# Cross-attention and mixture FFN on eight cores: Q ahead of the scale's spread and a smaller first key part, last value products token-wise with O turned beside them

## The chip, the cores and the metric

The kernel runs on the 8 NeuronCores of one Trainium2 chip, one batch element on each; the cores do not talk to each other. The metric is the device time of the slowest core in microseconds. Three runs of the kernel before gave 49.93, 49.96 and 50.12 us, median 49.96.

## What is computed

Each core has 256 tokens `x` (256 x 128) and a context of 512 rows (512 x 128). All is float32.

```python
qh = (layernorm(x) @ Wq.T)   # 16 heads of 8 columns, times D ** -0.5
kh = (ctx @ Wk.T)
vh = (ctx @ Wv.T)
attn = softmax(qh @ kh.T, axis=2)              # over the 256 queries, not over the keys
attn = attn / sum(attn, axis=-1)               # then normalised over the 512 keys
x = x + (attn @ vh) @ Wo.T
logits = x @ Wg.T                              # 8 experts, the best one is taken
xhat = layernorm(x)                            # eps 1e-5
y_e = gelu((xhat * s_e + b_e) @ W1_e + b1_e) @ W2_e + b2_e    # hidden width 32
out = x + y of the best expert
```

## The kernel before, in words

**Tiling.** Scores are kept transposed: a *unit* is one head and 128 keys on the partitions, with 256 queries along the row. 16 heads times 4 key blocks give 64 units, and two units share a PSUM bank `S[m % 4]`, so that there are 32 banks `m` in a ring of four (unit 1 alone lies in `O`). Four heads make a *group*: `k_rows[:, i]` holds the keys of group `i`, split into a rounded part and its rest so that single-pass matmuls keep the precision, and `q_block` holds the queries of one head with zeros elsewhere.

**Steady state.** For each bank TensorE makes two units of scores (L732), VectorE takes the negated maxima of both (L514), ScalarE makes two exponentials with their sums (L624). After eight units the reciprocals of the sums (L456) scale the values into `v_hat` (L352), and TensorE adds `v_hat` times `expd` into `O` (L740, `unit_values`), 9 columns to a head: 8 of values and one of ones, which gives the denominator.

**Order.** Every engine has its own program, written out by hand, with semaphores between them. The dictionaries `jobs` on TensorE and VectorE hang extra work behind a bank (`after(m, ...)`), and the constants at the top are those banks. An engine takes its instructions strictly in order, so a wait holds all that is behind it.

**Head.** SyncE loads `x`, then `key_pack` in two parts: `KEY_PARTS[0]` is Wk, 11 columns of constants and half of the context, `KEY_PARTS[1]` the other half. ScalarE's queue loads Wq. TensorE warms up with 28 matmuls on constants (L651), turns `x` (L666), centres Wq (L670), runs 3 more fillers, then projects group 0's keys of the first half (L656), for which ScalarE has first laid out Wk by heads (`wk_rows`, L597). `q_scale` (the layernorm's factor) is spread over the partitions (L676), Q of group 0 is projected (L681), then come the second half's keys (L656) and all keys (L660). VectorE needs `scale` in SBUF (L606) and Q in PSUM to make `q0` (L425), rounds it (L427), makes `q0_rows` (L429) and then the second half of `k_rows` (L418). Group 1's Q (L691) follows bank 2.

**Tail.** The last eight units are unit 56 to 63, in pieces of 4, 2, 1 and 1 (`PIECES`). For each piece VectorE makes reciprocal and `v_hat` (L480, L484), and TensorE adds it into `O`. The first three groups were copied and turned to tokens already in bank 29 (`turn_o`), and VectorE normalises them behind the last piece (`normalise`, L468, L470). Then for the last group: copy `O` out (VectorE, L528), turn it (TensorE, L829), reciprocal and product (L532, L536), turn `o_n` back to columns (L836), copy it (ScalarE, L630), and add the result into `x2` (L841) and the hidden layer (L844). Fillers stand between them (L651). ScalarE loads the Gelu table right behind its last exponential (L627). Then layernorm of `x2` on VectorE (L542 to L548), the power on GpSimd (L396), its spread (L850), the choice of expert (L552 to L560, turned by L854, copied by VectorE at L573), `hid_in` (L567), Gelu (L639), mask (L581), and the last matmuls (L867, L872).

## Time and profile before

| | us |
|---|---|
| median of three runs | 49.96 |
| the profiled execution, its own time | 49.99 |
| its span on the slowest core (core 0) | 48.2 |
| spans of the other seven cores | 47.7 to 48.1 |
| first exponential starts, core 0 | 9.57 |
| last exponential starts, core 0 | 36.19 |

The span runs from the first to the last instruction of a core; the profiled time is 1.8 us longer than the span. Busy shares of core 0: TensorE 87%, ScalarE 75%, VectorE 71%, GpSimd 40%. Such a share is a mean over stages: here there is a head until the exponentials start, a long stretch in which ScalarE runs one exponential after the other, and a tail behind the last one. In the rows below, start and length are in us, `xN` merges N instructions, and the bracket tells how long the engine was idle before and what ended it.

### The profile page before, as it was taken

To read this page: it belongs to the slowest core of one execution; us is meant where nothing else is said; L and a number is where in the kernel's file an instruction comes from. 1 tells how busy PE (TensorE), PEld (TensorE's weight loads), DVE (VectorE), ACT (ScalarE), POOL (GpSimd) and SP (SyncE) were. 2 spreads that over 40 slices of the span, in tenths; PEclk is the share of its full clock that TensorE was granted. 3 is DMA by queue.
4 is the path that set the end of the run, shared out by engine and by line. 5 is a ranking of instruction groups with operands and counts; after the bars stand their busy time and mean duration, and the time that the engine had idled before them with its cause. 6 is when DMAs were issued, how large, how long until landed. Compare 5 with 4: busy or idle time off the path is not lost.

```text
span 48.1 us, 1142 instructions; the slowest of 8 cores (47.7 to 48.2 us)
## 1 busy us (share of the span) xinstructions
PE 42.1 (87%) x346; PEld 28.8 (60%) x346; DVE 34.1 (71%) x98; ACT 36.3 (76%) x150; POOL 19.2 (40%) x48
## 2 busy tenths in 40 slices
PE   3999999789689699999999999699899999977900
PEld 3999895667478544388375454446533388765700
DVE  1033249899999996974997999978957852959420
ACT  0925266499999999999999999999999903609300
POOL 3875800799899892089028620300200000320000
PEclk9999999999999999999999999999999999999996
DMA  0393155002444322342210000000000000000021
GB/s 0 84 283 78 51 149 196 0 0 55 109 107 104 92 49 59 73 95 69 61 27 0 7 14 0 0 0 0 0 0 0 0 0 0 14 0 0 0 62 47
DMA packets 2134, 2.27 MB, mean 47 GB/s; under 512 B 456, under 2 KB 1616, under 8 KB 2128
## 3 DMA queue, kind: packets, MB, share of 16 engines
q1 hardware_dynamic: 1840, 2.06, 17.5%
q10 hardware_dynamic: 288, 0.13, 1.0%
q8 instruction: 3, 0.05, 0.4%
q14 instruction: 3, 0.02, 0.2%
HBM read 1.01 MB, written 0.13 MB: 24 GB/s over the span
## 4 chain that ended last, share of the span: by engine, by line
ACT 44%; PE 22%; issue 18%; DVE 8%; POOLq 2%; POOL 1%; DVEq 0%
ACT expd L624 43%; PE scores L651 7%; PE o_acc L740 2%; PE scores L656 2%; PE scores L732 2%; POOLq L76 2%; DVE neg_max L514 1%; PE mixed_too L676 1%; PE mixed_too L872 1%; DVE q_rows L429 1%; PE mixed L850 1%; PE mixed_too L867 1%; PE general L872 1%; DVE neg_max L508 1%; DVE q L425 1%
## 5 line engine op out<-in xcount | busy, mean ns | idle before, releaser
L624 ACT ACTIVATE expd<-scores,neg_max 128x256 f32<-128x256 f32 x63 | 27.0, 688 | 0.6 <-DVE neg_max L508 0.6
L624 ACT ACTIVATION_READ_ACCUMULATOR expd<-scores,neg_max 128x1 f32 x63 | 21.7, 394 | 0.0
L514 DVE TENSOR_REDUCE neg_max<-scores 128x2 f32<-128x512 f32 x31 | 20.1, 677 | 1.9 <-PE scores L732 1.7
L732 PE MATMUL scores<-q_block,k_rows 128*128 128x256 f32 x56 | 13.2, 325 | 1.6 <-ACT expd L624 1.1
L732 PEld LDWEIGHTS scores<-q_block,k_rows 128*128 128x128 f32 x56 | 8.4, 188 | 7.7 <-issue 7.3
L740 PE MATMUL o_acc<-expd,v_hat 128*32 128x256 f32 x128 | 10.1, 390 | 0.2 <-POOL v_hat L352 0.2
L317 POOL TENSOR_SCALAR q_block<-q_rows,key_pack 128x256 fp32r<-128x256 f32 x12 | 5.6, 478 | 3.1 <-DMA q_rows<-q_parts 3.0
L651 PE MATMUL scores<-const-bfloat16-1.0 128*128 128x128 bf16 x44 | 4.8, 285 | 0.8 <-PEq L919 0.8
L352 POOL TENSOR_TENSOR v_hat<-v_ones,recip_sum 128x72 f32<-128x72 f32 x7 | 2.2, 311 | 7.8 <-DVE recip_sum L456 7.8
L651 PEld LDWEIGHTS scores<-const-bfloat16-1.0 128*128 128x128 bf16 x44 | 4.3, 134 | 0.9 <-issue 0.7
L740 PEld LDWEIGHTS o_acc<-expd,v_hat 128*32 128x32 f32 x128 | 2.9, 108 | 3.1 <-DVE v_hat L484 0.9
L396 POOL TENSOR_TENSOR rstd<-var,minus_half 128x2 f32<-128x2 f32 x1 | 0.7, 705 | 7.4 <-DVE var L548 7.4
L639 ACT ACTIVATE hid<-hid_in,hid_bias 128x128 f32<-128x128 f32 x4 | 1.4, 393 | 1.2 <-DVE hid_in L567 1.2
L590 ACT ACT_TABLE_LOAD x1 | 1.3, 1283 | 1.2 <-PEq L919 1.2
L337 POOL TENSOR_SCALAR q_block<-q_rows,key_pack 128x256 fp32r<-128x256 f32 x2 | 0.9, 479 | 2.9 <-DVE q_rows L429 2.9
L405 DVE BATCH_NORM_STATS2 stats<-x_sb 128x6 f32<-128x128 f32 x2 | 0.5, 284 | 2.1 <-DMA x_sb<-x 2.1
L633 ACT ACTIVATE hid_raw<-scores 128x256 f32<-128x256 f32 x2 | 0.8, 383 | 1.1 <-PE scores L844 1.1
L732 PE MATMUL scores<-q_rows,k_rows 32*128 32x256 f32 x7 | 1.4, 321 | 0.2 <-DVE q_rows L429 0.2
L418 DVE SCALAR_TENSOR_TENSOR k_rows<-k_hi,key_pack,scores 128x256 fp32r<-128x256 f32 x1 | 0.5, 480 | 1.5 <-ACT k_hi L594 1.5
L732 PEld LDWEIGHTS scores<-q_rows,k_rows 32*128 32x128 f32 x7 | 1.0, 182 | 0.7 <-issue 0.6
L702 PE MATMUL o_acc<-wv_t,key_pack 128*128 128x128 f32 x8 | 1.3, 283 | 0.1
L345 POOL TENSOR_TENSOR k_parts<-k_all,k_parts 128x256 fp32r<-128x256 f32 x2 | 1.4, 730 | 0.0
(156 smaller groups left out, 65.8 us busy)
## 6 DMA issues: line engine op xcount, KB each, us to landing
k_rows<-k_parts SPq DMA_DIRECT2D x12, 64.0 KB, 2.0
ffn_pack<-ffn_in SPq DMA_DIRECT2D x1, 401.0 KB, 2.9
q_rows<-q_parts SPq DMA_DIRECT2D x8, 32.0 KB, 2.0
key_pack<-key_in SPq DMA_DIRECT2D x1, 197.5 KB, 2.5
x_sb<-x SPq DMA_DIRECT2D x1, 128.0 KB, 2.4
key_pack<-key_in SPq DMA_DIRECT2D x1, 128.0 KB, 3.9
wq_t<-query_in ACTq DMA_DIRECT2D x1, 64.0 KB, 2.6
wv_t<-value_in SPq DMA_DIRECT2D x1, 64.0 KB, 3.6
```

The source lines that it names most:

```text
L76: with ExitStack() as stack:
L317: pool.tensor_scalar(q_block[:, i - 1, j, :], q_rows[:, i - 1, :].bitcast(F32), of_head[:, j:j + 1], 1.0, ALU.mult, ALU.mult).then_inc(s[f ...
L345: pool.tensor_tensor(k_parts[:, 1, KEY_HALVES[n]], k_all[:, KEY_HALVES[n]], k_parts[:, 0, KEY_HALVES[n]].bitcast(F32), ALU.subtract).then_ ...
L352: pool.tensor_tensor(v_hat[:, half_units(i, half), slot(i)].rearrange("p (j b) c -> p j b c", b=PAIR), v_ones[:, half * PAIR:(half + 1) * ...
L514: dve.tensor_reduce(neg_max[:, m * PAIR:(m + 1) * PAIR], S[m % RING][:, :].rearrange("p (b n) -> p b n", b=PAIR), AX.X, ALU.max, negate=Tr ...
L590: act.activation(warm[:, :], zero[:, :], ACT.Exp)
L624: act.activation(expd[:, u, :], scores_of(u), ACT.Exp, bias=neg_max[:, u:u + 1], scale=1.0, accum_out=sum_of(u)).then_inc(s["exps_done"], 1)
L639: act.activation(hid[:, a, cols], hid_in[:, a, cols], ACT.Gelu, bias=hid_bias[:, a:a + 1], scale=1.0).then_inc(s["gelu_done"], 1)
L651: pe.matmul(bank[:, 0:P], busy, busy, start=True, stop=True)
L702: ins = pe.matmul(O[:, l * P:(l + 1) * P], ctx_t[:, l * P:(l + 1) * P], wv_t[:, :], start=True, stop=True)
L732: ins = pe.matmul(scores_of(m * PAIR + b), k, q, start=True, stop=True)
L740: return pe.matmul(O[j * ROWS:(j + 1) * ROWS, 0:N], v_hat[:, u, :], expd[:, u, :], start=(l == 0 and i in (0, PACKED)), stop=(l == LB - 1 ...
```

## The change

It touches both ends and leaves the banks between alone, but for one thing.

- **Key parts.** `key_in` now begins with `wk_rows` (Wk of group 0, already laid out by heads), followed by the constants, the context, and Wk at the end. It is loaded in three parts: 267 columns (137 KB), 128 columns (64 KB) and 384 columns (192 KB). ScalarE's copy L597 is gone. Group 0's keys are projected in pieces of 128, 128 and 256 columns; the last of them comes behind bank 1, so that its copy on ScalarE stands between the second and third exponential, and its product on VectorE behind the maxima of bank 2. Group 1's Q moves from bank 2 to bank 3.
- **Head order.** 26 warm-up matmuls; Wq is centred before `x` is turned; the first key piece and Q of group 0 come before `q_scale` is spread. ScalarE copies the raw Q, and VectorE multiplies it with the spread factor straight from PSUM.
- **Tail.** Units 56 to 61 go as before. The last two units are multiplied the other way round: `expd` is the stationary operand, 128 tokens at a time, and 9 columns of `v_hat` move, so that the result comes out token-wise. The part of `O` from the other units is turned by a matmul with the identity which adds into the same bank. `O` is copied by ScalarE, which loads the Gelu table only after it has copied the first half of `o_t`; VectorE copies the second half. Of the 16 fillers behind the last exponential 6 are left, all ahead of the second layernorm's spread.
- **End.** Two of the smaller steps change place: the experts' choice is turned between the two spreads (L850), ScalarE instead of VectorE copies it (ahead of the Gelus), and the start of `x2` and of the second half of the hidden layer move (the one ahead of the last group's values, the other behind `o_t`).

TensorE's head, before, from the warm-up to the last projection ahead of the scores (`mixed` is bank Z, `mixed_too` Y, `general` G, `o_acc` O):

```order
L651 MATMUL scores<-const-bfloat16-1.0 128x128 x28
L666 MATMUL scores<-ident_logits,x_sb 128x128 x2
L670 MATMUL scores<-wq_t,centre 128x128
L651 MATMUL scores<-const-bfloat16-1.0 128x128 x3
L656 MATMUL scores<-key_pack,wk_rows 128x256
L676 MATMUL mixed_too<-ident_logits,q_scale 128x128 x2
L681 MATMUL mixed<-x_t,wq_rows 128x256
L656 MATMUL general<-key_pack,wk_rows 128x256
L660 MATMUL scores<-key_pack 128x256
L660 MATMUL mixed<-key_pack 128x256
```

The same place now:

```order
L676 MATMUL scores<-const-bfloat16-1.0 128x128 x26
L689 MATMUL scores<-wq_t,centre 128x128
L693 MATMUL scores<-ident_logits,x_sb 128x128 x2
L681 MATMUL scores<-key_pack 128x128
L676 MATMUL scores<-const-bfloat16-1.0 128x128 x2
L700 MATMUL mixed<-x_t,wq_rows 128x256
L703 MATMUL mixed_too<-ident_logits,q_scale 128x128 x2
L681 MATMUL scores<-key_pack 128x128
L684 MATMUL scores<-key_pack 128x256
L684 MATMUL mixed<-key_pack 128x256
```

The centring of Wq and the first key piece moved ahead, Q (`mixed<-x_t,wq_rows`) moved ahead of the spread (`mixed_too`), and a key piece of 256 columns left this stretch.

ScalarE from the raw Q on, with the first exponentials, now (before, no copy stood between exponentials):

```order
L620 ACTIVATE q_raw<-mixed 128x256
L621 ACTIVATE wq_c<-scores 128x128
L611 ACTIVATE k_hi<-scores 128x128
L624 ACTIVATE scale<-mixed_too 128x256
L626 ACTIVATE k_all<-scores 128x256
L628 ACTIVATE k_all<-mixed 128x256
L641 ACTIVATE expd,mixed_too<-scores,neg_max 128x256
L641 ACTIVATE expd,mixed_too<-o_acc,neg_max 128x256
L611 ACTIVATE k_hi<-general 128x256
L641 ACTIVATE expd,mixed_too<-scores,neg_max 128x256 x6
```

The rounding of the last key piece (`k_hi<-general`) now stands between the second and the third exponential, and the copy of `scale` stands behind two others.

TensorE's tail, before, from the first of the last eight units' products to `x2`:

```order
L740 MATMUL o_acc<-expd,v_hat 32x256 x4
L811 MATMUL scores<-x_t,w_c 128x256
L740 MATMUL o_acc<-expd,v_hat 32x256 x4
L806 MATMUL mixed_too<-ident_logits,x_t 128x136
L829 MATMUL scores<-ident_logits,o_sb 128x128 x2
L806 MATMUL general<-ident_logits,x_t 128x136
L651 MATMUL mixed<-const-bfloat16-1.0 128x128 x3
L836 MATMUL mixed<-ident_logits,o_n 128x128
L836 MATMUL o_acc<-ident_logits,o_n 128x128
L651 MATMUL scores<-const-bfloat16-1.0 128x128 x5
L841 MATMUL mixed_too<-ffn_pack,o_t 128x136
L841 MATMUL general<-ffn_pack,o_t 128x136
```

The same place now:

```order
L768 MATMUL o_acc<-expd,v_hat 32x256 x6
L849 MATMUL scores<-v_hat,expd 128x9
L849 MATMUL mixed<-v_hat,expd 128x9
L865 MATMUL scores<-ident_logits,o_sb 128x128
L849 MATMUL scores<-v_hat,expd 128x9
L865 MATMUL mixed<-ident_logits,o_sb 128x128
L849 MATMUL mixed<-v_hat,expd 128x9
L871 MATMUL scores<-ident_logits,o_n 128x128
L804 MATMUL general<-ident_logits,x_t 128x136
L871 MATMUL o_acc<-ident_logits,o_n 128x128
L877 MATMUL mixed_too<-ffn_pack,o_t 128x136
L877 MATMUL general<-ffn_pack,o_t 128x136
```

The products of units 62 and 63 are now four matmuls of 9 columns (`v_hat,expd`), two before and two among the turning of `o_sb`; all eight fillers ahead of `x2` are gone, and both starts but one of `x2` have left this place.

The diff, cut to its core:

```diff
-WARMUPS = 28
-BUSY = {"keys": 3, "normalise": 3, "copy_o_t": 5, "rstd": 8}
...
-PROJECT_Q1 = 2
+WARMUPS = 26
+BUSY = {"keys": 2, "rstd": 6}
...
+PROJECT_K0 = 1
+PROJECT_Q1 = 3
...
-KEY_PARTS = (slice(0, P + CONSTS + L // 2), slice(P + CONSTS + L // 2, KEY_COLS))
...
+KEY_PARTS = (slice(0, CTX + P), slice(CTX + P, CTX + L // 2), slice(CTX + L // 2, KEY_COLS))
+K0_PIECES = (slice(0, P), slice(P, L // 2), slice(L // 2, L))
...
-            sp.dma_start(key_pack[:, KEY_PARTS[1]], key_in[:, KEY_PARTS[1]]).then_inc(s["rest_of_keys_loaded"], 16)
+            sp.dma_start(key_pack[:, KEY_PARTS[1]], key_in[:, KEY_PARTS[1]]).then_inc(s["more_keys_loaded"], 16)
+            sp.dma_start(key_pack[:, KEY_PARTS[2]], key_in[:, KEY_PARTS[2]]).then_inc(s["rest_of_keys_loaded"], 16)
...
-            dve.wait_ge(s["q0_projected"], 1)
-            dve.wait_ge(s["scale_ready"], 1)
-            dve.tensor_tensor(q0[:, :], scale[:, :], Z[:, 0:N], ALU.mult).then_inc(s["q0_made"], 1)
+            dve.wait_ge(s["q0_raw_ready"], 1)
+            dve.wait_ge(s["scale_spread"], 1)
+            dve.tensor_tensor(q0[:, :], q0_raw[:, :], Y[:, 0:N], ALU.mult).then_inc(s["q0_made"], 1)
...
+            after(PROJECT_K0 + 1, part_k0, len(K0_PIECES) - 1)
...
+                if n == 0:
+                    packed_recips()
...
-            dve.wait_ge(s["pv_done"], 2)
-            for t in range(NB):
-                cols = slice(t * P, (t + 1) * P)
-                dve.tensor_copy(o_sb[:, cols], O[:, cols]).then_inc(s["o_copied"], 1)
...
+            for t in range(NB):
+                turned = turned_bank(t)[:, 0:P].rearrange("p (j r) -> p j r", j=TILES)
...
+            dve.wait_ge(s["o_t_turned"], 2)
+            dve.tensor_copy(o_t[:, P:N], o_t_bank(1)[:, 0:P]).then_inc(s["o_t1_ready"], 1)
...
-            for a in range(HB):
-                scale_hidden(0, a)
-            dve.wait_ge(s["onehot_turned"], 1)
-            dve.tensor_copy(onehot_t[:, :], S[3][0:E, 0:N]).then_inc(s["onehot_t_ready"], 1)
-            for a in range(HB):
-                scale_hidden(1, a)
+            for t in range(NB):
+                for a in range(HB):
+                    scale_hidden(t, a)
...
-                act.activation(k0_hi[:, KEY_HALVES[n]], (S[2], G)[n][:, 0:L // 2], ACT.Copy).then_inc(s["k0_hi_ready"], 1)
-
-            act.wait_ge(s["keys_loaded"], 16)
-            act.activation(wk_rows[:, :].rearrange("p (j x c) -> p j x c", j=TILES, c=C), by_head(wk_t, 0),
-                           ACT.Copy).then_inc(s["wk_rows_ready"], 1)
+                act.activation(k0_hi[:, K0_PIECES[n]], k0_bank(n), ACT.Copy).then_inc(s["k0_hi_ready"], 1)
+
             act.wait_ge(s["x_turned"], 1)
             act.activation(x_t[:, :], S[0][:, 0:N], ACT.Copy).then_inc(s["x_t_ready"], 1)
+            hi_k0(0)
...
-            hi_k0(0)
-            act.wait_ge(s["scale_spread"], 1)
+            act.wait_ge(s["q0_projected"], 1)
+            act.activation(q0_raw[:, :], Z[:, 0:N], ACT.Copy).then_inc(s["q0_raw_ready"], 1)
+            act.activation(wq_c[:, :], S[1][:, 0:P], ACT.Copy).then_inc(s["wq_c_ready"], 1)
+            hi_k0(1)
+            act.wait_ge(s["q0_made"], 1)
             act.activation(scale[:, :], Y[:, 0:N], ACT.Copy).then_inc(s["scale_ready"], 1)
-            hi_k0(1)
...
+                if m == PROJECT_K0 - 1:
+                    hi_k0(len(K0_PIECES) - 1)
+
+            act.wait_ge(s["o_turned"], 1)
+            act.wait_ge(s["pv_done"], 2)
+            for t in range(NB):
+                cols = slice(t * P, (t + 1) * P)
+                act.activation(o_sb[:, cols], O[:, cols], ACT.Copy).then_inc(s["o_copied"], 1)
+            act.wait_ge(s["o_t_turned"], 1)
+            act.activation(o_t[:, 0:P], o_t_bank(0)[:, 0:P], ACT.Copy).then_inc(s["o_t0_ready"], 1)
...
-            for t in range(NB):
-                act.wait_ge(s["o_t_turned"], t + 1)
-                act.activation(o_t[:, t * P:(t + 1) * P], (Z, O)[t][:, 0:P], ACT.Copy).then_inc(s["o_t_ready"], 1)
...
+            act.wait_ge(s["onehot_turned"], 1)
+            act.activation(onehot_t[:, :], S[3][0:E, 0:N], ACT.Copy).then_inc(s["onehot_t_ready"], 1)
...
-            pe.wait_ge(s["x_loaded"], 16)
-            pe.wait_ge(s["ident_ready"], 1)
-            for t in range(NB):
-                ins = pe.transpose(S[0][:, t * P:(t + 1) * P], x_sb[:, t, :], ident[:, :])
...
             pe.wait_ge(s["queries_loaded"], 16)
             pe.wait_ge(s["centre_ready"], 1)
             pe.matmul(S[1][:, 0:P], centre[:, :], wq_t[:, :], start=True, stop=True).then_inc(s["wq_centred"], 1)
+            pe.wait_ge(s["x_loaded"], 16)
+            pe.wait_ge(s["ident_ready"], 1)
+            for t in range(NB):
+                ins = pe.transpose(S[0][:, t * P:(t + 1) * P], x_sb[:, t, :], ident[:, :])
+            ins.then_inc(s["x_turned"], 1)
+            pe.wait_ge(s["keys_loaded"], 16)
+            project_k0(0)
             keep_busy(S[3], BUSY["keys"])
-            pe.wait_ge(s["wk_rows_ready"], 1)
-            project_k0(0)
+            pe.wait_ge(s["x_t_ready"], 1)
+            pe.wait_ge(s["wq_rows_ready"], 1)
+            pe.matmul(Z[:, 0:N], wq_rows[:, 0, :], x_t[:, :], start=True, stop=True).then_inc(s["q0_projected"], 1)
             pe.wait_ge(s["q_scale_ready"], 1)
             for t in range(NB):
                 ins = pe.matmul(Y[:, t * P:(t + 1) * P], q_scale[:, t:t + 1].to_broadcast([P, P]), ident[:, :],
                                 start=True, stop=True)
             ins.then_inc(s["scale_spread"], 1)
-            pe.wait_ge(s["x_t_ready"], 1)
-            pe.wait_ge(s["wq_rows_ready"], 1)
-            pe.matmul(Z[:, 0:N], wq_rows[:, 0, :], x_t[:, :], start=True, stop=True).then_inc(s["q0_projected"], 1)
+            pe.wait_ge(s["more_keys_loaded"], 16)
+            pe.wait_ge(s["k0_ready"], 1)
+            project_k0(1)
...
-            project_k0(1)
             project_k(0)
-            pe.wait_ge(s["q0_made"], 1)
+            pe.wait_ge(s["q0_raw_ready"], 1)
             project_k(1)
...
+                    if m * PAIR + b == 1:
+                        pe.wait_ge(s["k0_ready"], 2)
...
+            after(PROJECT_K0, project_k0, len(K0_PIECES) - 1)
...
+            after(PROJECT_Q1, project_q1)
...
+            after(BANKS - 1, start_x2, 0)
...
+                i, j, l = of_unit(u)
+                return pe.matmul(turned_bank(t)[:, j * ROWS:j * ROWS + C + 1], expd[:, u, t * P:(t + 1) * P],
+                                 v_hat[:, u, 0:C + 1], start=(u == UNITS - TURNED), stop=False, skip_group_check=True)
...
+            start_hidden(0)
             first = LAST
-            for n, count in enumerate(PIECES):
-                if n < HB:
-                    start_hidden(n)
+            for n, count in enumerate(PIECES[:-TURNED]):
                 pe.wait_ge(s["last_v_hat_ready"], n + 1)
                 for u in range(first, first + count):
                     ins = unit_values(u)
                 first += count
             ins.then_inc(s["pv_done"], 1)
-            pe.wait_ge(s["wg_copied"], 1)
-            pe.wait_ge(s["recip_ready"], SHARED)
-            start_x2(0)
-            pe.wait_ge(s["exps_done"], UNITS)
+            pe.wait_ge(s["last_v_hat_ready"], len(PIECES) - 1)
+            for t in range(NB):
+                turned_values(UNITS - 2, t)
             for t in range(NB):
                 pe.wait_ge(s["o_copied"], 1 + t + 1)
-                pe.transpose(S[2 + t][:, 0:P], o_sb[:, t * P:(t + 1) * P], ident[:, :]).then_inc(s["o_turned"], 1)
-            pe.wait_ge(s["o_normed"], 1)
-            start_x2(1)
-            pe.wait_ge(s["recip_ready"], SHARED + 1)
-            keep_busy(Z, BUSY["normalise"])
+                pe.matmul(turned_bank(t)[:, 0:P], o_sb[:, t * P:(t + 1) * P], ident[:, :], start=False, stop=False,
+                          skip_group_check=True)
+                pe.wait_ge(s["last_v_hat_ready"], len(PIECES))
+                turned_values(UNITS - 1, t).then_inc(s["o_turned"], 1)
...
+                pe.transpose(o_t_bank(t)[:, 0:P], o_n[:, t, :, :, :].rearrange("p j i c -> p (j i c)"),
...
-            keep_busy(S[2], BUSY["copy_o_t"])
-            for t in range(NB):
-                pe.wait_ge(s["o_t_ready"], t + 1)
+                if t == 0:
+                    start_x2(1)
+            for t in range(NB):
+                pe.wait_ge(s[f"o_t{t}_ready"], 1)
                 pe.matmul(x2_bank(t)[:, 0:D + E], o_t[:, t * P:(t + 1) * P], wo_logits, start=False, stop=True,
                           skip_group_check=True).then_inc(s["x2_ready"], 1)
             for a in range(HB):
+                if a > 0:
+                    start_hidden(a)
...
-            for t in range(NB):
+            def spread_rstd(t):
                 pe.matmul(rstd_bank(t)[:, 0:P], rstd2[:, t:t + 1].to_broadcast([P, P]), ident[:, :], start=True,
                           stop=True).then_inc(s["rstd2_spread"], 1)
+
+            spread_rstd(0)
             pe.wait_ge(s["onehot_ready"], 1)
             for t in range(NB):
                 ins = pe.matmul(S[3][0:E, t * P:(t + 1) * P], onehot[:, t, :], ident_bf[:, :], start=True, stop=True)
             ins.then_inc(s["onehot_turned"], 1)
+            spread_rstd(1)
...
-            "key_in": np.concatenate([by_group(f("L0_xattn_Wk")), rests, of_head0.reshape(P, TILES), of_head.reshape(P, TILES),
-                                      ctx[b].T], axis=1),
+            "key_in": np.concatenate([wk_rows, rests, of_head0.reshape(P, TILES), of_head.reshape(P, TILES),
+                                      ctx[b].T, wk], axis=1),
```

## Rows read from the trace of the kernel before

**Rows 1.** Spans, core 0: span, mean granted TensorE clock
```profile
core 0: 48.2 us, clock 0.988
```

**Rows 2.** Chain of waits, core 0: start us, length us, what
```profile
1.18 3.68 DMA key_pack<-key_in
...
5.24 1.11 PE scores L656 x2
...
7.30 0.43 DVE q L425
...
9.57 8.57 ACT expd L624 x39
```

**Rows 3.** Timeline, TensorE, core 0, head: start, length, line, out<-in, shapes, count
```profile
0.76 3.15 PE L651 MATMUL scores<-const-bfloat16-1.0 128*128 128x128 bf16 x28 [0.76 <-PEq L919]
3.70 0.64 PE L666 MATMUL scores<-ident_logits,x_sb 128*128 128x128 f32 x2
4.13 0.64 PE L670 MATMUL scores<-wq_t,centre 128*128 128x128 f32 x2
...
6.17 0.61 PE L676 MATMUL mixed_too<-ident_logits,q_scale 128*128 128x128 f32 x4
```

**Rows 4.** TensorE line L656, core 0: duration ns min/median/max, first and last start
```profile
L656 PE MATMUL scores<-key_pack,wk_rows x2: 504/650/795, 5.2 to 5.8; 128*128 128x256 f32 x2
...
L656 PE MATMUL general<-key_pack,wk_rows x2: 379/380/380, 7.0 to 7.3; 128*128 128x256 f32 x2
```

**Rows 5.** Windows, core 0: busy PE, PEld, DVE, ACT, POOL, clock, DMA, GB/s
```profile
5.00:6.00 1.00, 0.84 (x3) 0.67 (x3) 0.09 (x1) 0.63 (x3) 1.00 (x2) 1.00 0.01 3
```

**Rows 6.** Timeline, ScalarE, core 4, head
```profile
3.70 0.31 ACT L597 ACTIVATE wk_rows<-key_pack 128x128 f32<-128x128 f32 x1 [1.04 <-DMA key_pack<-key_in]
...
9.47 0.47 ACT L624 ACTIVATE expd<-scores,neg_max 128x256 f32<-128x256 f32 x1 [0.63 <-DVE neg_max L508]
```

**Rows 7.** Timeline, ScalarE, core 0, from the second key copy
```profile
7.68 0.38 ACT L594 ACTIVATE k_hi<-general 128x256 fp32r<-128x256 f32 x1 [0.48 <-PE general L656]
7.96 0.27 ACT L608 ACTIVATE wq_c<-scores 128x128 f32<-128x128 f32 x1
...
9.99 0.48 ACT L624 ACTIVATE expd<-o_acc,neg_max 128x256 f32<-128x256 f32 x1
...
10.49 0.47 ACT L624 ACTIVATE expd<-scores,neg_max 128x256 f32<-128x256 f32 x1
```

**Rows 8.** Timeline, TensorE, core 0, one row of the middle
```profile
21.62 0.58 PE L764 MATMUL general<-ones,w_bias 128*128 128x1 f32 x4
```

**Rows 9.** Timeline, TensorE, core 0, tail
```profile
38.73 0.43 PE L829 MATMUL scores<-ident_logits,o_sb 128*128 128x128 f32 x2
...
40.57 0.39 PE L841 MATMUL general<-ffn_pack,o_t 128*128 128x136 f32 x2
...
43.98 0.48 PE L867 MATMUL mixed_too<-b_sb,onehot_t 8*128 8x128 f32 x2 [0.28 <-DVE onehot_t L573]
```

**Rows 10.** Timeline, VectorE, core 0, tail
```profile
37.41 0.17 DVE L484 TENSOR_TENSOR v_hat<-v_ones,recip_sum 128x9 f32<-128x9 f32 x1
...
39.07 0.32 DVE L532 RECIPROCAL last_recip_den<-scores 128x4 f32<-128x4 f32 x2 [0.29 <-PE scores L829]
...
41.00 0.30 DVE L542 BATCH_NORM_STATS2 stats<-general 128x6 f32<-128x128 f32 x1
...
43.51 0.41 DVE L573 COPY onehot_t<-scores 8x256 f32<-8x256 f32 x1
...
44.24 0.92 DVE L581 TENSOR_TENSOR hid_m<-hid,scores 128x128 f32<-128x128 f32 x4
```

**Rows 11.** Timeline, ScalarE, core 0, tail
```profile
37.20 1.28 ACT L627 ACT_TABLE_LOAD   x1
...
39.90 0.28 ACT L630 ACTIVATE o_t<-mixed 128x128 f32<-128x128 f32 x1 [1.21 <-PE mixed L836]
...
43.46 1.38 ACT L639 ACTIVATE hid<-hid_in,hid_bias 128x128 f32<-128x128 f32 x4 [1.22 <-DVE hid_in L567]
```

72 lines of the change are left out of this document (41 added, 31 removed).

## The prediction

> **What bounds the kernel now.** I read the spans first [rows 1]: core 0, with 48.2 us, is the slowest, and the profiled execution took 49.99, so 1.8 lie around the span; the median of the runs is 49.96, and what I subtract from 49.99 counts for it too. Then the chain of waits [rows 2]. The reader is to see three stretches: a chain through the key load, the first key projection and `q0` until the first exponential at 9.57; exponentials, one behind the other, until about 37.2, where the Gelu table load follows at once [rows 11]; and 11.0 us behind them. In the middle ScalarE is the bound, which the change leaves as it is, but for one copy. So the sum is made of the two ends.
>
> In the head three things can be late: the keys, the tensor clock and the engines' order. Core 0's first part of the keys landed 3.68 us after its issue, at 4.86 [rows 2]; core 4 had it by 3.70, and its first exponential began at 9.47 all the same, 0.10 ahead of core 0's [rows 6]. The clock is why. The same key projection took up to 795 ns for one of its two passes at 5.2 us and 380 at 7.0 [rows 4]: by those lengths TensorE is at the lower level (1.2 GHz) until about 5.9 and at 2.4 GHz then, having done nothing but fillers and small matmuls before [rows 3]. The granted-clock column reads 1.00 for 5 to 6 us as well [rows 5], so here the lengths tell it, not the column.
>
> In the tail the chain behind the last exponential is: last `v_hat` at 37.41 to 37.58, copy of `O`, turning (38.73), reciprocals (39.07), products, turning back, copies (39.90), `x2` (second half 40.57 to 40.96), its statistics at 41.00 [rows 9 to 11]. Later VectorE stands in line for the copy of the turned choice (43.51), the next `hid_in`, and the masks (44.24), while TensorE starts the biases at 43.98 [rows 9, 10].
>
> **The change, part by part.**
>
> *Head.* The warm-up is two fillers shorter; 28 fill the time from 0.76 to 3.70 [rows 3], so two are 0.21, of which I count 0.15, as Wq must land first. Centring (0.43 from 3.70 to 4.13 for work of this size) then turning (0.64 to its end) [rows 3]: x is turned at 3.55 + 0.43 + 0.64 = 4.62, its copy takes 0.38 like one of this size [rows 7], so Q can be projected from 5.02. Before it on TensorE stand the first key piece and two fillers. The first key load shrinks from 197.5 to 137 KB; If nothing of its 3.68 shrinks with it, it lands at 4.86 again, if all does, 1.1 earlier; I take 0.2, 4.65, near the first, since core 4's 3.70 [rows 6] shows that landings differ by more than their size explains and the slowest core decides. A piece of 128 columns takes 0.43 at the lower clock like L670 [rows 3], two fillers 0.21: Q starts at 5.3. It has the shape of L656, 0.43 at the high clock and 0.86 at the low; with the clock rising at 5.9 it is issued by 6.15. The spread follows with 0.61 to its end [rows 3]: 6.76. ScalarE has copied raw Q by then (6.3 to 6.7). So `q0` starts at 6.8 instead of 7.30 [rows 2], and the 2.27 from there to the first exponential stay. **-0.5.** Ends: 0 (keys as late as 5.1) and -1.2 (high clock throughout and keys early: 5.02 + 0.43 + 0.61 = 6.06). I am nearer the first, as the maximum over eight cores is taken. Covered, at nothing: `wk_rows` copy gone (the keys' landing replaces it); the second and third key loads, one more issue on SyncE and 64 KB more: the third must have landed when the spread is issued, 6.6, which is 4.5 after its issue near 2.1, where the loads of this head took 3.7 at most on core 0. If it takes over 5.3, it delays the scores one for one. The copy of `scale` is needed only by group 1's Q.
>
> The Trainium skill ("DMA: Bandwidth & Descriptors", Anatomy of one DMA) has about 2 us of a load as fixed whatever its size and moves the rest at 436 GB/s, which speaks against a smaller part: by it 60 KB less are worth 0.14, and the sum would be 48.5. Core 0's 3.68 lies above what the rule gives for this load, 2.5.
>
> *In the stream.* One copy of 256 columns goes between the second and third exponential. It holds ScalarE for 0.28 (7.68 to the next at 7.96), but the exponentials at 9.99 and 10.49 are 0.50 apart where the first two are 0.42 apart [rows 2, 7], so 0.08 is free: **+0.2**. VectorE gets 0.38 more in its queue, ahead of bank 3's maxima, and group 1's Q comes a bank later, behind it GpSimd's preparation of `q_block`. That must be ready for unit 16, about 6.6 us after the first exponential; I estimate some 0.4 of slack there, as ScalarE's pace gives it, and cost it at nothing. Ends +0.1 and +0.7.
>
> *Tail up to the statistics.* In parallel with the last reciprocal and `v_hat` (end 37.58 [rows 10]), ScalarE now copies `O` of the units before (0.28 like L630 [rows 11], from 37.2), and TensorE has unit 62's two small matmuls behind it. A matmul with a full weight load and hardly a column takes 0.22: two make the 0.58 of a row of the middle [rows 8] with 0.14 of drain. Turning one half takes 0.21 [rows 9], unit 63 another 0.22: 37.6 + 0.21 + 0.22 + 0.14 = 38.18 for the first reciprocal, instead of 39.07 [rows 10]. **-0.9.** From there: reciprocal and product 0.38, turning 0.33, for the second half 0.42 later; VectorE's copy 0.29, `x2` 0.39 [rows 9]: statistics of the second half at about 40.05 instead of 41.00, another **-0.05**. Ends: -0.5, if each small matmul costs double, and -1.2.
>
> What hides the rest: the Gelu load (1.28 [rows 11]) starts at 39.2 instead of 37.20 and ends, with its first use, at 40.7. The first half of the hidden layer is ready then; the second comes 0.86 later, copied by 41.7; the first to need them is `hid_in` at 42.1. So 0.4 of slack. Units 60 and 61, `start_x2` and `start_hidden` stand where TensorE waits for ScalarE or VectorE. Six fillers end at 41.5, just ahead of the spread.
>
> *End.* VectorE no longer copies the choice: 0.34 less between `hid_in` and the masks, which start at 44.24 [rows 10]. ScalarE does it ahead of the Gelus (43.46 [rows 11]); it is turned earlier by one spread (0.2), so they start as before. Biases come 0.4 earlier. **-0.3**, ends 0 (the Gelus wait for the copy) and -0.45.
>
> Sum: 49.99 - 0.5 + 0.2 - 0.95 - 0.3 = 48.44, told as **48.4 us**.
>
> **Rivals.**
> (a) *The head gives nothing on the slowest core:* the keys land at 5.0 or the third part late. For it: landings from 3.70 to 4.86 in one execution [rows 2, 6]. Against: the first part is smaller. 48.4 + 0.5 = 48.9.
> (b) *The Gelu load comes on the path.* It now stands between two copies of the tail. If switching costs its row once more, as draining, it ends at 42.0, the hidden copies at 42.7, the choice's copy at 43.0 and the Gelus start 0.5 later than I have them: 48.9. Against it: no gap on ScalarE on either side of the load in the row [rows 11]. The Trainium skill ("ScalarE: Activation LUTs", What ACT_TABLE_LOAD costs) has 1.28 plus a drain of 1.38, 2.66 together; the row agrees with the 1.28, and the drain is not seen where the engine had just finished.
> (c) *The stream stalls* at unit 16 because group 1's Q is late: up to +0.5, 48.9.
> (d) *Slower: the tensor clock falls in the tail.* Ten of 16 fillers go. If TensorE drops to 1.2 GHz, all of the tail's matmuls double: four small ones and turning 1.3, turning back and `x2` 0.4, spreads 0.4, biases 0.43, last products 0.86, of which some 2.0 lie on the path again: 50.4. It decides if the clock falls before the turning back; falling only behind `x2` it costs 1.3, 49.7, about no change. Against: the mean granted clock is 0.988 [rows 1], and TensorE is idle for less than 0.4 at a time in my timeline. The difference between 380 and 795 ns in rows 4 is what it would look like.
> (e) *The last products aren't faster token-wise*, since each loads 128 columns of weights for 9: that is my -0.5 end, 48.9.
>
> **How the numbers follow.** My forecast, with its own range of 47.8 to 48.8, 0.60. (a) 0.13, (b) 0.08, (c) 0.07, (e) 0.05, (d) 0.05, split between no change and slower; 0.02 for something I don't see. The range of 47.8 to 49.2 takes in a, b, c and e, with a pair of them together, and leaves out d and the far ends. A change of 0.5% (0.25 us) is about what a measurement of this kernel can tell from none. Over 0.5% faster: 0.88; within: 0.06; slower: 0.06.
>
> **What would show it.** First exponential of the slowest core at 8.9 to 9.2, and `q0` 2.3 ahead of it; a copy between the second and third exponential and no gap over 0.1 near unit 16; the first reciprocal of the tail 1.0 behind the last exponential's end instead of 1.9, the second half's statistics 2.9 behind it instead of 3.8; the masks 5.8 behind it instead of 7.1. Wrong if ScalarE idles behind the Gelu load for more than 0.1 on the way to the hidden copies' reader, if the small matmuls take over 0.4, if matmuls of the tail take twice their rows, or if the head's Q waits for keys beyond 5.1.

## The result: slower, and the profile after

The changed kernel takes 50.56 us (median of 5), the kernel before beside it 49.98: the ratio is 1.0091, with a 95% interval of 1.0062 to 1.0119. I had told 48.4 and a range to 49.2, with 0.06 for slower. In two of the five runs, which read 51.5, one core of the eight stood over 1 us behind the next one; such runs are not in the ratio, and without them the median is 50.45.

The spans of the profiled execution, of which core 5 is one of those late cores (it comes below):

```profile
core 0: 48.1 us, clock 1.000
...
core 4: 48.5 us, clock 0.989
core 5: 49.7 us, clock 0.966
```

Core 0 is as fast as before [rows 1], and core 4, the slowest undisturbed one, takes 0.3 longer than the slowest core before (48.2). Both ends did become shorter. On core 4 the first exponential starts 0.20 earlier than before's slowest, the stretch from the last exponential's start to the end of the span is 11.5 instead of 12.0, and between first and last exponential there are 27.64 us instead of 26.6. So about 1.0 was lost in the middle, which the change was said to leave alone.

Core 4's chain of waits shows where (start, length, what):

```profile
10.72 0.48 DVE k_rows L435
11.33 0.68 PE general L717 x2
12.04 0.43 DVE q L454
12.53 0.41 POOL q_hi L377
13.03 0.49 POOL q_rest L379
13.59 0.74 POOL q_rows L382
14.42 0.93 POOL q_block L334 x2
16.11 0.73 POOL q_parts L348
16.84 0.47 POOL q_block L334
17.55 0.47 PE scores L760 x2
18.02 0.57 PE o_acc L768 x8
18.59 0.43 PE scores L760 x2
...
23.02 0.36 PE scores L760 x2
23.40 0.70 DVE neg_max L536
24.12 2.30 ACT expd L641 x11
```

Before, the middle of this view was one row, exponentials from 9.57 on [rows 2]. Now it goes from the last key piece's rows (L435) through group 1's Q on TensorE (L717) and VectorE (L454), six rows of GpSimd, to the scores of bank 11 at 17.55. From there TensorE alternates values and scores at 1.0 us a bank until 23.0, and only then ScalarE is the bound. The same on core 0, TensorE's timeline after the change (start, length, line, out<-in, what ended the idle time):

```profile
10.97 0.67 PE L717 MATMUL general<-x_t,wq_rows 128*128 128x256 f32 x2 [0.18 <-DVE k_rows L435]
...
14.78 0.47 PE L760 MATMUL scores<-q_block,k_rows 128*128 128x256 f32 x2 [0.90 <-ACT expd L641]
...
17.18 0.47 PE L760 MATMUL scores<-q_block,k_rows 128*128 128x256 f32 x2 [0.68 <-POOL q_block L334]
```

and before it:

```profile
9.70 0.59 PE L691 MATMUL general<-x_t,wq_rows 128*128 128x256 f32 x2
...
16.72 0.47 PE L732 MATMUL scores<-q_block,k_rows 128*128 128x256 f32 x2 [0.39 <-ACT expd L624]
```

Group 1's Q started 0.13 behind the first exponential (9.57) and now starts 1.96 behind it (9.01). Bank 11 was 7.15 behind it and is 8.17: 1.02 later, the whole loss of the middle.

The head, group 0's Q on core 4 and then, in a second view, on core 1:

```profile
5.14 1.22 PE L700 MATMUL mixed<-x_t,wq_rows 128*128 128x256 f32 x2
```

```profile
5.13 0.80 PE L700 MATMUL mixed<-x_t,wq_rows 128*128 128x256 f32 x2
```

Before, these two passes took 0.60 on every core, at 6.07 to 6.62. Now they start 0.4 to 1.5 earlier, but on some cores, by their length, at the lower level of TensorE's clock, and the first exponential starts at 9.37 on core 4 and at 8.81 on core 1. One execution says little about the slowest core: in the profiled executions of the six kernels with the head of before it starts its exponentials at 9.56 to 9.90, in those of the seven with this head (the change and the runs below, without the one with four token-wise units, where one core is late) at 9.34 to 9.67.

The tail on core 0, of TensorE, then ScalarE, then VectorE:

```profile
37.70 0.39 PE L849 MATMUL scores<-v_hat,expd 128*128 128x9 f32 x2
37.95 0.37 PE L849 MATMUL mixed<-v_hat,expd 128*128 128x9 f32 x2
38.21 0.49 PE L865 MATMUL scores<-ident_logits,o_sb 128*128 128x128 f32 x2
38.54 0.29 PE L849 MATMUL scores<-v_hat,expd 128*128 128x9 f32 x2
38.68 0.47 PE L865 MATMUL mixed<-ident_logits,o_sb 128*128 128x128 f32 x2
...
43.20 0.49 PE L888 MATMUL o_acc<-ident_logits,rstd 128*128 128x128 f32 x2
```

```profile
36.63 0.87 ACT L641 ACTIVATE expd<-scores,neg_max 128x256 f32<-128x256 f32 x1
36.98 0.61 ACT L641 ACTIVATION_READ_ACCUMULATOR expd<-scores,neg_max 128x1 f32 x1
37.88 0.45 ACT L650 ACTIVATE o_sb<-o_acc 128x128 f32<-128x128 f32 x2 [0.29 <-PE o_acc L768]
...
39.99 1.28 ACT L653 ACT_TABLE_LOAD   x1
41.28 0.20 ACT L653 ACTIVATE warm<-zero 128x1 f32<-128x1 f32 x1
```

```profile
38.86 0.18 DVE L552 RECIPROCAL last_recip_den<-scores 128x4 f32<-128x4 f32 x1 [0.60 <-PE scores L849]
...
39.31 0.18 DVE L552 RECIPROCAL last_recip_den<-mixed 128x4 f32<-128x4 f32 x1
...
41.02 0.30 DVE L562 BATCH_NORM_STATS2 stats<-general 128x6 f32<-128x128 f32 x1 [0.16 <-PE general L877]
...
44.13 1.04 DVE L598 TENSOR_TENSOR hid_m<-hid,scores 128x128 f32<-128x128 f32 x4
```

The last exponential ends at 36.98 + 0.61 = 37.59. Behind that end:

| us behind the last exponential's end | before [rows 10] | told | after |
|---|---|---|---|
| first reciprocal | 1.89 | 1.0 | 1.27 |
| second half's statistics | 3.82 | 2.9 | 3.43 |
| masks | 7.06 | 5.8 | 6.54 |

### The profile page after: what moved, and what is told of

The parts are those of the page before. It is cut to its first block, busy times and chain, and to the rows that moved or that the text cites. A ratio compares the mean times of both kernels' runs of the same rounds, so it can differ in the third digit from the quotient of the medians.

```text
span 49.7 us, 1139 instructions; the slowest of 8 cores (47.7 to 49.7 us)
## 1 busy us (share of the span) xinstructions
PE 42.6 (86%) x341; PEld 28.7 (58%) x341; DVE 34.0 (68%) x97; ACT 37.5 (75%) x153; POOL 19.3 (39%) x48
## 2 busy tenths in 40 slices
DMA packets 2278, 2.33 MB, mean 47 GB/s; under 512 B 472, under 2 KB 1760, under 8 KB 2272
## 4 chain that ended last, share of the span: by engine, by line
PE 46%; ACT 15%; DVE 12%; POOL 8%; DMA 8%; issue 4%; SPq 1%; POOLq 0%; DVEq 0%
ACT expd L641 15%; PE o_acc L768 13%; PE scores L760 9%; DMA key_pack<-key_in 8%; DVE neg_max L536 4%; POOL q_block L334 3%; PE scores L843 2%; PE scores L882 2%; POOL q_rows L382 1%; POOL q_parts L348 1%; PE general L717 1%; PE mixed_too L913 1%; DVE q_rows L446 1%; POOL q_rest L379 1%; PE mixed L700 1%
## 5 line engine op out<-in xcount | busy, mean ns | idle before, releaser
L641 ACT ACTIVATE expd<-scores,neg_max 128x256 f32<-128x256 f32 x63 | 27.5, 603 | 2.3 <-DVE neg_max L536 1.4
L641 ACT ACTIVATION_READ_ACCUMULATOR expd<-scores,neg_max 128x1 f32 x63 | 17.9, 308 | 0.0
L768 PE MATMUL o_acc<-expd,v_hat 128*32 128x256 f32 x124 | 10.6, 421 | 0.0
L676 PE MATMUL scores<-const-bfloat16-1.0 128*128 128x128 bf16 x34 | 3.7, 288 | 0.8 <-PEq L962 0.8
L676 PEld LDWEIGHTS scores<-const-bfloat16-1.0 128*128 128x128 bf16 x34 | 3.3, 133 | 0.9 <-issue 0.7
L435 DVE SCALAR_TENSOR_TENSOR k_rows<-k_hi,key_pack,scores 128x128 fp32r<-128x128 f32 x2 | 0.7, 344 | 1.7 <-ACT k_hi L611 1.7
L681 PE MATMUL scores<-key_pack 128*128 128x128 f32 x4 | 0.9, 319 | 0.9 <-DMA key_pack<-key_in 0.9
L611 ACT ACTIVATE k_hi<-scores 128x128 fp32r<-128x128 f32 x2 | 0.6, 278 | 1.2 <-PE scores L681 1.2
L728 PE MATMUL o_acc<-wv_t,key_pack 128*128 128x128 f32 x8 | 1.3, 284 | 0.2 <-ACT expd L641 0.2
## 6 DMA issues: line engine op xcount, KB each, us to landing
key_pack<-key_in SPq DMA_DIRECT2D x1, 133.5 KB, 3.9
```

The source lines that it names most:

```text
L641: act.activation(expd[:, u, :], scores_of(u), ACT.Exp, bias=neg_max[:, u:u + 1], scale=1.0, accum_out=sum_of(u)).then_inc(s["exps_done"], 1)
L676: pe.matmul(bank[:, 0:P], busy, busy, start=True, stop=True)
L728: ins = pe.matmul(O[:, l * P:(l + 1) * P], ctx_t[:, l * P:(l + 1) * P], wv_t[:, :], start=True, stop=True)
L768: return pe.matmul(O[j * ROWS:(j + 1) * ROWS, 0:N], v_hat[:, u, :], expd[:, u, :], start=(l == 0 and i in (0, PACKED)), stop=((i == PACKED ...
```

## The experiments

Each was timed in five rounds against the kernel before. Theory A at the start: the loss comes from group 1's Q, a bank later and behind the last key piece.

**One end at a time.** The head of the change with the tail of before, and the reverse:

```diff
-WARMUPS = 28
-PROJECT_Q1 = 2
+WARMUPS = 26
+PROJECT_K0 = 1
+PROJECT_Q1 = 3
...
```

> The head of the change (key parts, order, raw Q, late last key piece, group 1's Q behind bank 3) with the tail of before. Theory A (the first exponential comes earlier, but group 1's Q comes too late for GpSimd's q_block, so TensorE enters its crowded stretch of 1.0 us a bank late, and the exponentials lose 1.0 us): first exponential 0.2 to 0.6 earlier than before, first to last exponential 27.6 us instead of 26.6, time 50.4 to 51.0. Rival B (the head is a gain, the loss lies in the tail): 49.4 to 49.8.

```diff
+TURNED = 2
-BUSY = {"keys": 3, "normalise": 3, "copy_o_t": 5, "rstd": 8}
+BUSY = {"keys": 3, "rstd": 6}
...
```

> The tail of the change with the head of before. Theory A: the tail alone is worth what the trace of after shows behind the last exponential, 0.45 to 0.5 less: 49.4 to 49.6, first to last exponential 26.6 us. Rival B: 50.2 or more.

The head alone: 50.97 us, ratio 1.0198 (1.0169 to 1.0227), 27.62 to 27.66 between first and last exponential. The tail alone: 49.63, ratio 0.9934 (0.9905 to 0.9963), 26.6 between them. The tail is a gain of 0.3, the head a loss of 1.0.

**Q's place alone, in the kernel before.**

```diff
-PROJECT_Q1 = 2
+PROJECT_Q1 = 4
```

> The kernel before with one number changed: group 1's Q behind bank 4 instead of bank 2, so that it is some 1.2 us later and nothing else is added. Theory A: GpSimd's products for bank 11 end 0.9 later, TensorE's scores of bank 11 start at about 17.5 instead of 16.72, the exponentials stall by 0.6 to 0.9 in all: 50.6 to 50.9. Rival C (the stall comes from the copy between exponentials and VectorE's extra product, not from Q's lateness): 50.0.

```diff
-PROJECT_Q1 = 2
+PROJECT_Q1 = 3
```

> The kernel before with PROJECT_Q1 = 3 instead of 2 and nothing else, the position that the change gives to group 1's Q, with VectorE's key rows not in front of it. Theory A (in the change Q came 1.27 us later, at 10.97 instead of 9.70, of which the bank alone is some 0.4 to 0.9, the last key piece's rounding and rows the rest): first to last exponential 26.9 to 27.4 against 26.6 before and 27.6 in the change, median 50.3 to 50.8. Rival B (a bank later costs nothing while the piece is not in G): first to last exponential 26.6, median 50.0. Rival C (the bank's place alone is all of it): 27.6, median 51.0.

Bank 4: 51.92, ratio 1.0277 (1.0216 to 1.0337), 27.84 to 27.88 between first and last exponential on six cores; more time than I expected, as in every run one core or more also had its clock fall (below), so that the ratio is not the price of the bank alone. Bank 3: 50.46, ratio 1.0075 (1.0043 to 1.0106), 26.94 to 26.98 on seven cores. So one constant makes the kernel slower. "Costs nothing" is refuted; the bank's place alone is a third of the middle's loss.

**The last key piece out of Q's way.** The whole change, the piece in bank Z, so that Q needn't wait for its rows, and Q after bank 2, then after bank 1:

```diff
-PROJECT_Q1 = 3
+PROJECT_Q1 = 2
...
-            return (S[2][:, 0:P], S[2][:, P:L // 2], G[:, 0:L // 2])[n]
+            return (S[2][:, 0:P], S[2][:, P:L // 2], Z[:, N:N + L // 2])[n]
...
-                pe.wait_ge(s["k0_ready"], len(K0_PIECES))
```

> The whole change, but the last key piece goes to the upper half of bank Z instead of G, so that group 1's Q no longer waits for it and is made behind bank 2 as before. The copy between the exponentials and VectorE's product stay. Theory A: first to last exponential 26.8 to 27.0 us instead of 27.6, time 49.7 to 49.9. Rival C: as the whole change, 50.4 to 50.6.

> The whole change with the last key piece in bank Z and group 1's Q another bank earlier (after bank 1). Theory A: the Q is no longer on the path once TensorE's bank 11 waits for ScalarE's ring (idle 0.38 <-ACT in the run with Q after bank 2), so nothing is gained: first to last exponential 26.8, median 49.5 to 49.7. Rival B (the Q's path still sets part of the stream): first to last exponential 26.6 or less, median 49.4.

With Q after bank 2: 49.60, ratio 0.9921 (0.9891 to 0.9952), 26.80 to 26.85. TensorE's rows of it, core 0:

```profile
16.71 0.47 PE L761 MATMUL scores<-q_block,k_rows 128*128 128x256 f32 x2 [0.38 <-ACT expd L641]
```

The idle time ahead of bank 11 is 0.38, as before (0.39), instead of 0.68, and the change is faster than the kernel before once Q is early again. So the late Q is the main cause. Which move makes it late is settled less far, because this run undoes three things: the buffer, with its wait, the bank, and the order of Q and the values' projection. In the change that projection (L728, at 10.12) stands ahead of Q behind bank 3; in the kernel before with Q after bank 3 it stands behind Q (10.20, then 10.63). The last wait ahead of Q in the change is for `k_rows`, but it is only 0.18 long (the row at 10.97 above). So without the wait Q would still have stood behind the values until about 10.8, and with the wait alone it would have started at 10.97 all the same: an estimate from these rows, as neither was run by itself.

This version is as fast as the change's tail with the head of before (49.63): the gain of the new head and the cost of its late key piece cancel, as far as these runs tell them apart. After bank 1 it is 49.79 and 26.96 to 27.03, against what both theories expected: Q itself is earlier by 0.24, but an exponential at 10.86 is now 0.57 ahead of its next, and bank 11 is 0.15 later. Why is open.

**The copy out of the stream.** The piece is projected in the head and rounded ahead of the first exponential; first with its rows behind bank 2, then in bank G with its rows before the first maximum:

```diff
+            project_k0(2)
             project_k(1)
...
-            after(PROJECT_K0, project_k0, len(K0_PIECES) - 1)
```

> The whole change, but the last key piece is projected in the head, before the second half of the raw keys, into the upper half of bank Z; ScalarE rounds it there ahead of the first exponential, where it sat idle 0.92 us (8.41 to 9.34 in the run with the piece in bank Z), and no copy stands between exponentials. Theory A (TensorE's path through group 1's Q set the middle; ScalarE's copy in the stream costs 0.28 by itself): first exponential within 0.1 of the run with the piece in bank Z, first to last exponential 26.5 to 26.65 instead of 26.8, median 49.3 to 49.5. Rival B (the head on TensorE is what sets the first exponential, and another matmul there is paid in full): first exponential 0.3 to 0.45 later, stream 0.25 shorter, median 49.6 to 49.8.

```diff
             part_k0(1)
+            part_k0(2)
...
-            after(PROJECT_K0 + 1, part_k0, len(K0_PIECES) - 1)
```

> As the run with the piece in the head, but the piece goes to bank G and is rounded between the two raw halves' copies, and VectorE makes its key rows before the first maximum instead of behind bank 2, where they and group 1's Q left one exponential 0.68 instead of 0.42 behind the one before. Theory A (that gap is VectorE's queue): the gap goes, first to last exponential 26.5, first exponential 0 to 0.15 later against q0's start, median 49.35 to 49.55. Rival B (VectorE's key rows hold the first maximum back by all of their 0.47): first exponential 2.6 to 2.8 behind q0's start instead of 2.3 to 2.4, median 49.6 to 49.8.

Both 49.52, ratios 0.9899 (0.9874 to 0.9925) and 0.9898 (0.9861 to 0.9935); 26.74 to 26.78 and 26.52 to 26.56 between first and last exponential. The gap behind bank 2 went as told, but there the first exponential came up to 1.0 later against `q0` on some cores (core 6: `q0` 6.12, first exponential 9.43, so 3.31 behind it instead of 2.33). Part of that is a wait of TensorE for a later part of the keys, 0.41 long on core 6; the piece's own projection takes another 0.43 there. The two versions take the same time.

**Does TensorE bound the middle?** By now a number stood out, from all profiles (core 0, us behind the first exponential):

| kernel | Q of group 1 | bank 11's scores | last exponential | bank 11 to last |
|---|---|---|---|---|
| before | 0.13 | 7.15 | 26.62 | 19.47 |
| piece in G, head | 0.06 | 7.07 | 26.52 | 19.45 |
| piece in Z | 0.53 | 7.37 | 26.84 | 19.47 |
| Q after bank 3 | 0.69 | 7.51 | 26.95 | 19.44 |
| the change | 1.96 | 8.17 | 27.62 | 19.45 |
| Q after bank 4 | 2.15 | 8.41 | 27.86 | 19.45 |
| fillers after 7 to 10 | 1.96 | 9.01 | 28.47 | 19.46 |

So I put fillers into the kernel before, in that last stretch and behind it:

```diff
-FILL = {8: 3, 9: 8}
+FILL = {8: 3, 9: 8, 13: 8}
```

> The kernel before with 8 filler matmuls behind bank 13, 8 x 0.054 = 0.43 us of TensorE at the high clock. Theory A (from bank 11 on TensorE is the bound, until the first layer's products are through at about 23): bank 11 to the last exponential 19.9 instead of 19.45, median 50.3 to 50.5. Rival B (ScalarE bounds the middle, TensorE has slack): 19.45 and median 49.9 to 50.1.

```diff
-FILL = {8: 3, 9: 8}
+FILL = {8: 3, 9: 8, 26: 8}
...
+                    if m > COPY_MERGED:
+                        pe.wait_ge(s["wg_o_ready"], 1)
```

> The kernel before with the same 8 fillers behind bank 26. Theory A (behind bank 16 the exponentials run one behind the other and TensorE has slack again): bank 11 to the last exponential 19.45 as before, median 49.9 to 50.1. Rival B (TensorE is the bound up to the last exponential): 19.9, median 50.3 to 50.5.

After bank 13: 50.52, ratio 1.0083 (1.0046 to 1.0121), bank 11 to the last exponential 19.93 (+0.46). After bank 26: 50.07, ratio 0.9998 (0.9964 to 1.0032), 19.46. TensorE's and then ScalarE's rows with the fillers after bank 13, core 0:

```profile
18.28 0.64 PE L651 MATMUL general<-const-bfloat16-1.0 128*128 128x128 bf16 x8
18.85 0.64 PE L740 MATMUL o_acc<-expd,v_hat 128*32 128x256 f32 x8
19.42 0.50 PE L732 MATMUL scores<-q_block,k_rows 128*128 128x256 f32 x2
```

```profile
19.94 0.92 ACT L624 ACTIVATE expd<-scores,neg_max 128x256 f32<-128x256 f32 x1
20.68 0.60 ACT L624 ACTIVATE expd<-scores,neg_max 128x256 f32<-128x256 f32 x1
```

Of the 0.57 of fillers (18.28 to 18.85), which I had expected to take 0.43, 0.46 come back: 0.33 of it at this exponential, which stands 0.74 instead of 0.41 behind its predecessor. Already in the kernel before, TensorE is the bound from bank 11 on, with no idle time, and a delay of bank 11 is paid in full, as the table shows. Behind bank 26 it has slack. That the bound changes at the first layer's products is read from the chain of waits (23.0 on core 4); no run placed it.

**The falling clock.** Core 5 of the change, in windows (length, busy TensorE, weight load, VectorE, ScalarE, GpSimd, then granted clock):

```profile
14.00:16.00 2.00, 1.17 (x14) 1.11 (x15) 1.70 (x5) 2.00 (x11) 1.90 (x6) 1.00 0.41 98
16.00:17.00 1.00, 0.56 (x7) 0.35 (x4) 1.00 (x3) 1.00 (x6) 1.00 (x3) 1.00 0.16 40
17.00:18.00 1.00, 0.77 (x6) 0.58 (x10) 0.89 (x3) 1.00 (x5) 0.84 (x3) 0.60 0.25 65
18.00:19.00 1.00, 1.00 (x9) 0.19 (x9) 0.69 (x1) 1.00 (x7) 0.88 (x2) 0.50 0.19 51
19.00:20.00 1.00, 1.00 (x8) 0.65 (x10) 0.22 (x1) 0.93 (x6) 0.00 (x0) 0.50 0.52 123
```

TensorE was busy for 1.73 of 3.0 us here (before, on this core, for 2.56), then ran at the lower level, 1.2 GHz, for about three. Two attempts to fill the thin stretch:

```diff
-FILL = {8: 3, 9: 8}
+FILL = {7: 10, 8: 8, 9: 10, 10: 10}
```

> The whole change with more filler matmuls behind banks 7 to 10 (10, 8, 10, 10 instead of 0, 3, 8, 0), where TensorE waits. Theory C (the fall of one core's granted clock to 0.5 between 17 and 21 us, in 2 of 5 runs of the change, follows TensorE's thin stretch at 14 to 17): no run above 50.9, all of them at 50.3 to 50.7, and the first to last exponential 27.6 as before, since group 1's Q still comes late. Rival D (the fall has nothing to do with that stretch): again 1 to 3 of 5 runs at 51 or more. Rival E (the late Q costs only through the clock): all runs below 50.0.

```diff
-FILL = {8: 3, 9: 8}
+FILL = {8: 3, 9: 8, 10: 10}
```

> The whole change with 10 more filler matmuls behind bank 10 alone, where TensorE waits 0.68 us for GpSimd's q_block. Theory C (the fall of one core's granted clock between 17 and 21 us, in 2 of 5 runs of the change, follows TensorE's thin stretch at 14 to 17): at most 1 of 6 runs at 51 or more, the others at 50.3 to 50.7 as the change, first to last exponential 27.6. Rival D (the fall has nothing to do with that stretch): about 2 in 5 of the runs at 51 or more. If the fillers hold bank 11 back, first to last exponential rises by their excess, 0.1 to 0.2.

The first: 51.25, ratio 1.0243 (1.0207 to 1.0278), with no fall in six runs. The fillers behind bank 7 had to wait 1.02 for VectorE's `q_all` (L458), so bank 11 came 0.84 later still: no fall, but at a price that hides any gain. The second: 50.45, ratio 1.0060 (1.0027 to 1.0093), no clock below 0.98 in eleven runs, but two runs at 51.7 with one core late at clock 1.0. So I had counted wrongly: a late core is not always one whose granted clock fell. In the change only one of the two was, too few to tell from none in eleven. Only with Q after bank 4 is a fall frequent (a core at 0.966 or less in each of six runs), but its trace speaks against the thin stretch as the cause. There core 5 falls behind that stretch, at 17.4; cores 2 and 4 fall at 13.3, ahead of it, with TensorE busy for 11 to 13 us without a gap, and core 1 already at 10.8. Core 2:

```profile
13.00:14.00 1.00, 0.92 (x4) 0.69 (x4) 0.89 (x3) 1.00 (x7) 0.74 (x2) 0.70 0.52 121
14.00:15.00 1.00, 1.00 (x6) 1.00 (x5) 0.39 (x1) 1.00 (x6) 0.87 (x2) 0.50 0.32 76
```

And core 0 of the change was busy for 1.72 us of the same three (14 to 17) and kept its clock. What brings the fall about stays open. A fall doesn't always cost time either: from first to last exponential cores 2 and 4 took 27.88 and 27.84, as the others.

The late cores whose granted clock reads 1.00 are another thing. Two traces have one, and in both it loses its time in the head. With 24 warm-up matmuls (the last experiment below) core 5 starts its exponentials at 10.91, the others by 9.55. Its projection of the raw keys, and then that of core 4 in the same execution:

```profile
7.84 1.06 PE L683 MATMUL scores<-key_pack 128*128 128x256 f32 x2
```

```profile
6.16 0.70 PE L683 MATMUL scores<-key_pack 128*128 128x256 f32 x2 [0.15 <-DMA key_pack<-key_in]
```

By these lengths core 5's TensorE still runs at the lower level at 8 us and has it behind it by 9.4, where the next such pair takes 0.60. Core 3 of the version with four token-wise units shows the same (1.06 at 8.11; first exponential at 10.69). The late cores of the other runs left no trace.

**The tail.** On top of the piece in Z, two orders of TensorE, and then two more units token-wise:

```diff
-                if t == 0:
-                    start_x2(1)
+            start_x2(1)
...
             spread_rstd(0)
+            spread_rstd(1)
             pe.wait_ge(s["onehot_ready"], 1)
```

> The run with the piece in bank Z, and in the tail two places changed on TensorE: x2's start for the second half stands behind the second turning of O instead of between the two, and the second half's spread of 1/std ahead of the choice's turning instead of behind it. Theory A (these two waits are part of what the tail gave less than forecast): second half's statistics 0.05 to 0.1 earlier against the last exponential's end, second spread at 42.6 instead of 43.2 and masks 0.1 to 0.2 earlier, unless the choice's turning, now behind it, holds the masks back; median 49.35 to 49.55. Rival B (the choice's way sets the masks): masks where they were, median 49.6.

```diff
-            for n, count in enumerate(PIECES[:-TURNED]):
+            for n, count in enumerate(PIECES[:-TURNED - 1]):
...
+            for u in (UNITS - 4, UNITS - 3):
+                for t in range(NB):
+                    turned_values(u, t)
```

> The run with the piece in bank Z, with units 60 and 61 also token-wise (four units instead of two), so that the copy of O waits for no wide product of them (it waited 0.29 us behind the last exponential's end). Theory A (TensorE itself is full there: four more small matmuls of 0.25 each take more than the wide product's 0.63 and the copy's wait): O's turning starts 0.2 to 0.4 later against the last exponential's end, first reciprocal 1.5 to 1.7 behind it instead of 1.27, median 49.8 to 50.0. Rival B (the copy's wait is what sets the turning): copy at the last exponential's end, first reciprocal 1.0 to 1.1 behind it, median 49.35 to 49.45.

The order gave nothing: 49.67, ratio 0.9920 (0.9895 to 0.9944); statistics again 3.43 behind the last exponential's end. The second spread came at 42.16, 0.3 earlier against that end, but the choice's copy, which stands ahead of the Gelus on ScalarE, 0.2 later, and the masks too (6.71 behind that end instead of 6.54):

```profile
42.79 0.37 ACT L658 ACTIVATE onehot_t<-scores 8x256 f32<-8x256 f32 x1 [0.83 <-PE scores L895]
```

Four units token-wise: 51.31, ratio 1.0263 (1.0218 to 1.0307). On core 2, at full clock, `O` is copied at once, but TensorE has no gap from 35.9 to its turning at 37.29, and the first reciprocal is 1.55 behind the last exponential's end instead of 1.27: TensorE is full there, as theory A said. What I had not expected is core 0:

```profile
38.00:39.00 1.00, 0.94 (x9) 0.78 (x8) 0.75 (x4) 0.09 (x1) 0.00 (x0) 1.00 0.00 0
39.00:40.00 1.00, 1.00 (x6) 0.89 (x5) 0.29 (x1) 0.98 (x2) 0.00 (x0) 0.64 0.00 0
40.00:41.00 1.00, 1.00 (x5) 0.91 (x4) 0.73 (x4) 0.70 (x2) 0.00 (x0) 0.50 0.08 16
41.00:42.00 1.00, 1.00 (x3) 0.76 (x3) 0.90 (x8) 0.38 (x1) 0.64 (x1) 0.50 0.00 0
```

The granted clock falls to the lower level for three microseconds on four of the eight cores (three to five in the other runs), whose spans are 1.3 longer. No run of this version is without the fall, so its ratio is not the price of the fuller TensorE alone.

**The head's queue.** On top of the piece in G, each by itself: no fillers ahead of Q, and two warm-up matmuls fewer.

```diff
-BUSY = {"keys": 2, "rstd": 6}
+BUSY = {"keys": 0, "rstd": 6}
```

> The run with the piece in the head in bank G, without the two fillers between the first key piece and Q. Theory A (Q waits for ScalarE's copy of x, which ends at 5.07, so the fillers only fill its wait): Q starts where it did, 5.13 on cores whose x was turned at 4.02, first exponentials unchanged, median 49.4 to 49.6. Theory B (the fillers are in Q's way): Q and the first exponential 0.1 to 0.2 earlier, median 49.3 to 49.4. Theory C (fewer fillers delay the doubling of TensorE's rate): Q's pair of matmuls takes 1.22 instead of 0.70 on more cores, first exponentials later, median 49.7 or more.

```diff
-WARMUPS = 26
+WARMUPS = 24
```

> The same run with 24 warm-up matmuls instead of 26. Theory A (x and Wq have landed by 3.3 us on most cores and TensorE's queue is what x waits for): x is turned at 3.8 instead of 4.02, Q starts 0.2 earlier, but at the slowest core the half rate lasts as long as before, so that its first exponential gains 0 to 0.1; median 49.35 to 49.55. Theory B (the queue decides at the slowest core too): first exponential of the slowest core 0.2 earlier, median 49.3. Theory C (fewer fillers delay the doubling): slower, 49.7 or more.

49.31, ratio 0.9868 (0.9832 to 0.9905), and 49.38, ratio 0.9861 (0.9831 to 0.9890): neither to be told from the run that they start from. Without the two fillers Q starts at 5.1 on half of the cores as before and the slowest core's first exponential is at 9.36, with a Q of 1.22 again. With 24 warm-up matmuls four cores have a Q of 1.17 to 1.22, where there was none and, without the fillers, one, and the slowest core but the late one starts its exponentials at 9.55; two of its six runs have a late core. All four versions with the piece in the head beat both kernels, with medians of 49.3 to 49.5.

## Why the prediction was wrong

**The failed step is "in the stream".** It was told as +0.2 for the copy, with group 1's Q a bank later "costed at nothing", on an estimate of 0.4 slack "as ScalarE's pace gives it". It measured +1.02. Three things were wrong. The slack was taken against ScalarE's pace, but from bank 11 on TensorE sets it, so the slack is that of bank 11, and it is nothing: with Q after bank 3, 0.33 of bank 11's delay of 0.36 came through. The Q is not just a bank later (0.56 in the kernel before) but 1.83 us against the first exponential: it needs bank G, which the last key piece holds until VectorE has made its rows behind bank 2, and it now stands behind the values' projection as well. I had seen the moves and the queue, but not that the one waits for the other. And the parts don't add: the bank alone gives 0.36, the late key piece without the wait 0.22 (piece in Z), together 1.02; how the rest divides between the wait and the order was not measured.

**Rival (c)** named this mechanism, at 0.07 and "up to +0.5", with its place at unit 16, which is bank 8; it is bank 11, units 22 and 23. The price was half of the real one. The exponentials have gaps at several banks (on core 0 from 12.17 to 12.84, and from 16.51 to 17.21), none of them large: one asks for the bank whose delay is never made up.

**The head, -0.5:** right for core 0, where `q0` starts at 6.68 (told 6.8) and the first exponential at 9.01, 2.33 behind it (told 2.27). But the slowest core is another one now, and there the step is worth 0.2: Q was moved forward to where TensorE's clock has not risen on every core. I had the clock rise at 5.9 from one core's rows [rows 4] and took it for all. On core 4 Q was issued by 6.16, as told (6.15), but the spread behind it took 0.78 instead of 0.61, and `q0` started at 7.04. This is nearly rival (a), by another cause: the first key part took 2.4 to 3.9 us to land and held Q up by 0.9 only on core 5. The part is 133.5 KB where the one before was 197.5, so 64 KB less and not 60 (the 137 is in another unit). The Trainium skill ("DMA: Bandwidth & Descriptors", Anatomy of one DMA), with its fixed 2 us and 436 GB/s, a fit for transfers that GpSimd issues, where SyncE issues these, has 0.15 for that. On core 0 the landing went from 3.68 [rows 2] to 2.9, but the spread over cores of one run is larger than either figure, so no run here decides it.

**The tail to the statistics, -0.95:** measured -0.39. The small matmuls were priced about right (0.22 to 0.25 from one to the next, told 0.22). Mis-sized were the turning, 0.33 instead of 0.21 until the next matmul starts, and the start of `O`'s copy, which waited 0.29 for the wide product of units 60 and 61. Removing that wait doesn't help, as TensorE is full there. And from the first reciprocal to the statistics it is 2.16, not the 1.87 told and more than the 1.93 before, where the two halves are now made one behind the other (38.86, 39.31) and both reciprocals were one row before.

**The end, -0.3:** measured -0.13. The Gelus stand behind the choice's copy on ScalarE and behind the second spread, now at 43.20.

**Rival (b)** did not happen: the table load ends at 41.27 and its first use starts at 41.28. The Trainium skill ("ScalarE: Activation LUTs", What ACT_TABLE_LOAD costs) has 1.28 for the load, which this row confirms, and a drain of 1.38 on top, which here again is not seen. **Rival (d)** did not happen in the change, but four token-wise units instead of two make it happen, so two is near the edge. **Rival (e)** is not what happened: per unit and half the small matmuls cost what I said.

With the failed step at nothing but its copy, and the other terms as measured, the sum is 49.99 - 0.2 + 0.2 - 0.4 - 0.1 = 49.5, near what the piece in Z measured (49.60). With +1.02 in its place it is 49.99 - 0.2 + 1.02 - 0.39 - 0.13 = 50.29, where the runs without a late core read 50.45 to 50.56: their slowest cores had spans of 48.7 to 48.8, the traced core 4 had 48.5. The missing 0.2 to 0.3 has no trace; the spread of the head over cores and executions, 0.3 above, is large enough for it.

## What to carry to other kernels

A busy engine's "bound" is a property of a stretch: before costing a late operand at nothing, find the bank from which another engine runs without gaps, and ask whether the operand arrives in time for that one. When work takes over a buffer, write down who must read it before the next user may write: such a wait links two moves that look independent. And when an operation is moved towards the start, price it at the clock of its new place on the slowest core, not on the one whose trace one happens to read.

## What I had not expected of the hardware

- The time from bank 11 to the last exponential was 19.44 to 19.51 us on every core whose granted clock stayed up until then, in seventeen of the eighteen kernels (the other has the fillers after bank 13): a stretch in which first TensorE and then ScalarE has no idle time repeats within 0.07, whatever came before it.
- The rise of TensorE's clock comes at another time on each core: with the piece in Z, the same two passes of Q started at 5.13 on four cores and took 0.70 on three of them and 1.22 on the fourth, under a granted-clock column that says 1.00. Now and then one core has it some three us later still, at about 9, and such a core is late by over 1 us with no sign in that column.
- The granted clock also fell to 0.50 in mid-kernel: on one core of the change behind a stretch with TensorE idle for 1.3 of 3 us, on cores of the version with Q after bank 4 with TensorE busy before it as well (low for some 3 us on two cores, for 7 on one), and on four cores with TensorE hardly idle, behind token-wise products of 9 columns. In the tail it cost these cores 1.3 us; in the middle it cost 1.5 on core 5 of the change and nothing on two cores of the version with Q after bank 4.
